# Four gated layers on one core: moving work off VectorE in layer 1 attention, and a reordered layer 3

### What does this kernel compute?

```
x = x + tanh(g_xattn[i]) * attention_i(layernorm(x), ctx or mask)
x = x + tanh(g_ffn[i])   * ffn_i(layernorm(x))
```

```
scores = maximum(q @ k.T / sqrt(8) + mask, float32 lowest)
a_scores = tanh(gate) * softmax(q @ a_k.T / sqrt(8))
out = (softmax(scores) @ v + a_scores @ a_v) @ Wo
```

```
scores = softmax(xf @ gate_w.T)           # 64 experts
topk_w, topk_idx = top_k(scores, 6)       # each expert takes 64 tokens at most, in order
routed = sum over the six of w * (silu(g) * u) @ down
shared = (silu(xf @ sg.T) * (xf @ su.T)) @ sd
y = routed + shared
```

### What does the change do?

Three parts.

1. Layer 1 attention. The maxima stay float32 until they are turned: PE turns the 128x32 float32 tile, ACT copies the turned 32x128 rows out of PSUM twice (as bfloat16, the high part, and as float32), POOL subtracts, ACT makes the middle part, POOL the low part, and SP sends when the low part is there. The mask clamp goes from DVE to POOL, in the same half steps. The output sum goes from DVE to ACT (a scaled copy out of the bank, which frees it) and POOL (the addition into x, one half step later). All of `dve_split_top`, `dve_mask` and `dve_add` leaves DVE.
2. Layer 3 attention. `pe_rank` moves behind the transposition, one head of the output projection moves from the second range to the first, the routing of block 12 moves from the end of block 14's steps to behind the addition in block 15's first, and the first stages of the shared expert for block 0 move from after the loop into its last steps (with other banks).
3. The tail. ACT normalises blocks 8 to 15 for the shared expert (scale and shift, the shifts made in one DVE instruction), PE adds four of the six routed rows and DVE two, and the combination of blocks 0 to 7 comes one iteration later.

```diff
@@ l1_attention
-    top_rest = mem.f32(H1)
-    top_part = [mem.bf16(3 * H1) for _ in range(2)]
-    top_row = [mem.bf16(P, 96) for _ in range(2)]
+    top_full, top_rest = mem.f32(P, H1), mem.f32(P, H1)
+    top_row = [[mem.bf16(P, H1) for _ in range(3)] for _ in range(2)]
+    y_t = mem.f32(D)
...
     def pe_turn_top(b):
-        pe.wait_ge(*top_split.at(b + 1))
+        pe.wait_ge(*a_maxed.at(4 * b + 4))
         pe_take_pro(top_kept, b + 1)
-        pe.transpose(pro_bank.bitcast(BF16)[0:96, 0:P], top_part[b % 2], m.ident_bf).then_inc(*top_turned.up())
+        pe.transpose(pro_bank[0:H1, 0:P], top_t[b % 2], m.ident).then_inc(*top_turned.up())
...
     def pe_project_out(b):
-        pe_take_pro(x_done, b + 1)
+        pe_take_pro(proj_read, b + 1)
...
-                if (u + AHEAD) % 4 == 3:
-                    dve_split_top((u + AHEAD) // 4)
...
+        if b:
+            act.wait_ge(*top_left.at(b))
+        act.activation(top_row[b % 2][0], pro_bank[0:H1, 0:P], ACT.Copy).then_inc(*top_hi.up())
+        act.activation(top_full, pro_bank[0:H1, 0:P], ACT.Copy).then_inc(*top_kept.up())
+
+    def act_mid_top(b):
+        act.wait_ge(*top_left.at(b + 1))
+        act.activation(top_row[b % 2][1], top_rest, ACT.Copy).then_inc(*top_mid.up())
+
+    def act_projected(b):
+        act.wait_ge(*projected.at(b + 1))
+        if b:
+            act.wait_ge(*x_done.at(b))
+        act.activation(y_t, pro_bank[:, 0:D], ACT.Copy, scale=m.gates[:, 1:2]).then_inc(*proj_read.up())
...
-        for at, i, work in ((-3, 0, act_keep_top), (-1, 0, act_values), (5, 1, act_keep_top), (8, 1, act_values)):
+        for at, i, work in ((-3, 0, act_keep_top), (-2, 0, act_mid_top), (-1, 0, act_values), (5, 1, act_keep_top), (6, 1, act_mid_top), (8, 1, act_values),
+                            (19, 0, act_projected), (30, 1, act_projected)):
...
+    def pool_rest_top(b):
+        pool.wait_ge(*top_hi.at(b + 1))
+        pool.wait_ge(*top_kept.at(b + 1))
+        pool.tensor_tensor(top_rest, top_full, top_row[b % 2][0], ALU.subtract).then_inc(*top_left.up())
+
+    def pool_lo_top(b):
+        pool.wait_ge(*top_mid.at(b + 1))
+        pool.tensor_tensor(top_row[b % 2][2], top_rest, top_row[b % 2][1], ALU.subtract).then_inc(*top_lo.up())
...
+        for at, i, work in ((-6, 0, pool_mask), (-3, 0, pool_rest_top), (-2, 0, pool_lo_top), (2, 1, pool_mask), (5, 1, pool_rest_top), (6, 1, pool_lo_top),
+                            (20, 0, pool_add), (31, 1, pool_add)):
...
     def sp_send_top(b):
-        sp.wait_ge(*top_kept.at(b + 1))
+        sp.wait_ge(*top_lo.at(b + 1))
@@ l3_attention
-            if r == 1 and 3 <= b <= NB + 2:
-                pe_rank(b - 3)
...
             if 1 <= u <= NU:
                 pe_turn(u - 1)
+            if r == 1 and 3 <= b <= NB + 2:
+                pe_rank(b - 3)
             if 1 <= b <= NB:
-                pe_project_out(b - 1, *((0, 3), (3, 7), (7, 10), (10, H3))[r])
+                pe_project_out(b - 1, *((0, 4), (4, 7), (7, 10), (10, H3))[r])
...
+            if u == NU - 2:
+                shared.pe_turn(0)
+            if u == NU - 1:
+                shared.pe_up(0)
...
+                if b == NB - 1:
+                    dve_route_top(b - 3)
...
-            if r == 3 and 2 <= b < NB - 1:
+            if r == 3 and 2 <= b < NB - 2:
                 dve_route_top(b - 2)
@@ l3_experts
-            for k in range(3):
-                last = pe.matmul(sd_bank[b][:, 0:D], m.ident, g_t[b][:, k], start=False, stop=k == 2)
+            for k in range(4):
+                last = pe.matmul(sd_bank[b][:, 0:D], m.ident, g_t[b][:, k], start=False, stop=k == 3)
...
+    def dve_shared_late():
+        for b in range(FIRST, NB + 3):
+            if FIRST + 1 <= b <= NB:
                 dve_shared_gate(b - 1)
-            if lo >= FIRST and b - lo - 1 in range(FIRST):
-                dve_combine(b - lo - 1)
-            if b >= lo + 3:
-                if lo >= FIRST:
-                    dve_combine_rest(b - 3)
+            if b - FIRST - 2 in range(FIRST):
+                dve_combine(b - FIRST - 2)
+            if b >= FIRST + 3:
+                dve_combine_rest(b - 3)
                 dve_shared_add(b - 3)
...
+    def act_shared_norm(b):
+        act.wait_ge(*shift_ready.at(1))
+        act.wait_ge(*s_turned.at(b - 1))
+        act.activation(sx_t[b % 2], m.X[b], ACT.Identity, bias=route.shift[:, b:b + 1], scale=route.norm[b][:, 1:2]).then_inc(*s_norm.up())
```

More of the change, by code:

```diff
@@ L1863, in dve_adapter_max @@
         dve.wait_ge(*a_scored.at(n + 1))
+        if s == 0 and b >= 2:
+            dve.wait_ge(*top_turned.at(b - 1))
         dve.tensor_reduce(top_t[b % 2][:, 8 * s:8 * s + 8], split_cols(adapter_bank, 8), AXX, ALU.max, negate=True).then_inc(*a_maxed.up())
-    def dve_split_top(b):
-        top, chain = top_t[b % 2], m.chain
-        hi, mid, lo = (top_part[b % 2][:, H1 * i:H1 * i + H1] for i in range(3))
-        dve.wait_ge(*a_maxed.at(4 * b + 4))
-        if b >= 2:
-            dve.wait_ge(*top_turned.at(b - 1))
-        dve.tensor_copy(hi, top).then_inc(*chain.up())
-        dve.wait_ge(*chain.now())
-        dve.tensor_tensor(top_rest, top, hi, ALU.subtract).then_inc(*chain.up())
-        dve.wait_ge(*chain.now())
-        dve.tensor_copy(mid, top_rest).then_inc(*chain.up())
-        dve.wait_ge(*chain.now())
-        dve.tensor_tensor(lo, top_rest, mid, ALU.subtract).then_inc(*top_split.up())
     def dve_normalise(n):
@@ L1907, in dve_pro_slot @@
                 work(pair)
-        for at, i, work in ((-6, 0, dve_mask), (2, 1, dve_mask), (19, 0, dve_add), (30, 1, dve_add)):
-            pair = in_pair(g, at)
-            if pair is not None:
-                work(2 * pair + i)
     def dve_program():
@@ L2037, in pool_shift, with pool_mask, pool_add @@
         pool.tensor_tensor(d3, d3, mx.unsqueeze(2).broadcast_to([P, 4, S]), ALU.add).then_inc(*shifted_pool.up())
+    def pool_rest_top(b):
[5 more added lines that the diff above has]
+        pool.tensor_tensor(top_row[b % 2][2], top_rest, top_row[b % 2][1], ALU.subtract).then_inc(*top_lo.up())
+    def pool_mask(b):
+        pool.wait_ge(*mask_in[b % 2].at(16 * (b // 2 + 1)))
+        pool.tensor_scalar(mask_t[b % 2], mask_t[b % 2], LOWEST, None, ALU.max).then_inc(*mask_ready.up())
+    def pool_add(b):
+        pool.wait_ge(*proj_read.at(b + 1))
+        pool.tensor_tensor(m.X[b], m.X[b], y_t, ALU.add).then_inc(*x_done.up())
     def pool_roots(pair):
@@ L2053, in pool_pro_slot @@
                 pool_lo(3 * pair + i)
+        for at, i, work in ((-6, 0, pool_mask), (-3, 0, pool_rest_top), (-2, 0, pool_lo_top), (2, 1, pool_mask), (5, 1, pool_rest_top), (6, 1, pool_lo_top),
+                            (20, 0, pool_add), (31, 1, pool_add)):
+            pair = in_pair(g, at)
+            if pair is not None:
+                work(2 * pair + i)
     def pool_program():
@@ L3196, in __init__ @@
     def __init__(self, m, mem):
-        self.norm = [mem.f32(2) for _ in range(NB)]
+        self.norms = mem.f32(2 * NB)
+        self.norm = [self.norms[:, 2 * b:2 * b + 2] for b in range(NB)]
+        self.shift = mem.f32(NB)
         self.slot = [mem.f32(8).bitcast(U32) for _ in range(NB)]
@@ L3444, in pe_program @@
         pe_project_out(last, 12, H3)
-        shared.pe_turn(0)
         shared.pe_turn(1)
-        shared.pe_up(0)
         pe_rank(last - 1)
@@ L3651, in dve_program @@
                 dve_query_sums(b // 2 + 1)
+            if u == NU - 3:
+                shared.dve_norm(0)
             if 1 <= u <= NU:
@@ L3666, in dve_program @@
         dve_route_slots(last - 2)
-        dve.wait_ge(*route.norm_kept.at(NB - 1))
-        shared.dve_norm(0)
+        shared.dve_norm(1)
         dve_route_max(last - 1)
-        shared.dve_norm(1)
+        shared.dve_gate(0)
         dve_route_top(last - 1)
@@ L3675, in dve_program @@
         dve_route_norm(last)
-        shared.dve_gate(0)
         shared.dve_norm(2)
@@ L3779, in act_program @@
                 act_keep_x(b // 2 + 2)
+            if u == NU - 1:
+                shared.act_keep(0)
         last = NB - 1
         act_keep_e(NU - 1)
+        shared.act_tanh(0)
         act_route_keep(last - 1)
         act_route_exp(last - 1)
-        shared.act_keep(0)
         shared.act_keep(1)
-        shared.act_tanh(0)
         shared.act_tanh(1)
@@ L3918, in l3_experts @@
     x_bank, up_bank, h_bank, down_bank = ([m.bank(2 * i), m.bank(2 * i + 1)] for i in range(4))
-    sx_bank = [m.bank((0, 4)[b % 2] if b < FIRST else b % 2) for b in range(NB)]
+    sx_bank = [m.bank((4, 0)[b % 2] if b < FIRST else b % 2) for b in range(NB)]
     su_bank = [m.bank((5, 6)[b % 2] if b < FIRST else 2 + b % 2) for b in range(NB)]
@@ L4052, in dve_shared_norm @@
         s = route.norm[b]
+        dve.wait_ge(*route.norm_kept.at(b + 1))
         if b >= 2:
```

48 lines of the change are left out of this document (22 added, 26 removed).

### What does the profiler show before the change?

How to read it: one execution, slowest core, us unless ns; L and a number is a source line. 1 busy time by engine, 2 the same in 40 slices (tenths; PEclk the granted TensorE clock), 3 DMA queues, 4 the chain that set the end, 5 groups by cost and what they waited for, 6 DMA issues and landing times.

```text
span 2047.0 us, 35070 instructions
## 1 busy us (share of the span) xinstructions
PE 1745.3 (85%) x12205; PEld 1189.2 (58%) x12205; DVE 1452.9 (71%) x3568; ACT 926.9 (45%) x2158; POOL 681.9 (33%) x799
## 2 busy tenths in 40 slices
PE   6888889969987888888787777787999999987897
PEld 2444444637656667767575555455667667666454
DVE  8888873624489999999747888854576676666547
ACT  2666663204326666666544555333444444433241
POOL 3221110176833333332234454120133323322340
PEclk7999999989998998998988899798999999999898
DMA  4344422049754333333014543009000000030767
GB/s 105 97 119 95 95 53 79 11 142 357 246 152 85 74 74 75 75 74 67 31 56 103 143 124 85 16 29 312 1 22 31 31 8 3 13 93 1 222 219 298
DMA packets 180429, 200.34 MB, mean 98 GB/s; under 512 B 86500, under 2 KB 150129, under 8 KB 176928
## 3 DMA queue, kind: packets, MB, share of 16 engines
q1 hardware_dynamic: 161920, 155.92, 28.2%
q0 software_dynamic: 15168, 41.54, 5.7%
q10 hardware_dynamic: 3168, 0.66, 0.2%
HBM read 131.88 MB, written 75.44 MB: 101 GB/s over the span
## 4 chain that ended last, share of the span: by engine, by line
PE 49%; DVE 33%; issue 8%; ACT 6%; DMA 2%; POOL 2%; ACTq 1%; SPq 0%; DVEq 0%; POOLq 0%
PE psum L3371 4%; PE psum L3297 3%; PE psum L389 3%; PE psum L3364 3%; DVE sbuf L537 3%; DVE sbuf L1857 2%; PE psum L1029 2%; PE psum L1302 2%; DVE sbuf L1864 2%; PE psum L352 2%; ACT sbuf L3729 2%; PE psum L3346 2%; PE psum L1321 2%; PE psum L2195 1%; PE psum L374 1%
## 5 line engine op out<-in xcount | busy, mean ns | idle before, releaser
L3729 ACT ACTIVATE sbuf<-psum,sbuf 128x128 f32<-128x128 f32 x256 | 113.7, 454 | 179.5 <-DVE sbuf L3543 179.5
L537 DVE TENSOR_REDUCE sbuf<-psum 128x2 f32<-128x512 f32 x256 | 164.8, 684 | 32.4 <-PE psum L352 31.2
L1980 ACT ACTIVATE sbuf<-psum 128x512 f32<-128x512 f32 x256 | 139.7, 597 | 105.5 <-PE psum L1732 91.4
L190 POOL TENSOR_TENSOR sbuf<-sbuf 128x1 f32<-128x1 f32 x128 | 72.6, 569 | 312.3 <-DVE sbuf L182 312.2
L681 ACT ACTIVATE sbuf<-psum 128x1024 f32<-128x1024 f32 x128 | 130.6, 1023 | 44.0 <-PE psum L374 37.1
L3371 PE MATMUL psum<-sbuf 128*128 128x256 f32 x512 | 124.1, 386 | 8.4 <-DVE sbuf L3561 8.4
L3818 POOL DMA_INDIRECT l_slot_inputs<-sbuf x96 | 95.1, 991 | 102.0 <-DVE sbuf L3614 77.0
L352 PE MATMUL psum<-sbuf 112*128 112x256 bf16 x512 | 105.5, 291 | 21.3 <-DVE sbuf L537 16.4
L3297 PE MATMUL psum<-sbuf 128*128 128x256 f32 x512 | 115.8, 379 | 0.8 <-ACT sbuf L3693 0.8
L3297 PEld LDWEIGHTS psum<-sbuf 128*128 128x128 f32 x512 | 96.1, 190 | 20.5 <-issue 8.8
L3371 PEld LDWEIGHTS psum<-sbuf 128*128 128x128 f32 x512 | 93.9, 193 | 19.9 <-issue 8.5
(11 more groups left out here) (425 smaller groups left out, 4507.2 us busy)
## 6 DMA issues: line engine op xcount, KB each, us to landing
l_pair_outputs<-sbuf SPq DMA_DIRECT2D x24, 512.0 KB, 6.7
sbuf<-in_l_gu_pairs SPq DMA_DIRECT2D x32, 384.0 KB, 6.5
sbuf<-l_pair_outputs SPq DMA_DIRECT2D x16, 768.0 KB, 15.4
sbuf<-l_q_parts SPq DMA_DIRECT2D x16, 384.0 KB
l_q_parts<-sbuf SPq DMA_DIRECT2D x64, 96.0 KB, 2.2
sbuf<-l_q_parts SPq DMA_DIRECT2D x32, 192.0 KB
l_k_parts<-sbuf SPq DMA_DIRECT2D x64, 96.0 KB, 2.2
sbuf<-l_k_parts SPq DMA_DIRECT2D x32, 192.0 KB
```

Of the source, the lines that this page charges most:

```text
L537: dve.tensor_reduce(top3[:, 2 * hp:2 * hp + 2, c], score_bank[v % 2].rearrange("p (j t) -> p j t", j=2), AXX, ALU.max, negate=True).then_i ...
L1980: act.activation(e_t[i % 4][:, h * BANK:(h + 1) * BANK], turn_bank[:, h * BANK:(h + 1) * BANK], ACT.Exp).then_inc(*exped.up())
L3729: last = act.activation(e_t[u % 3][:, j * P:(j + 1) * P], score_bank[:, j * P:(j + 1) * P], ACT.Exp, bias=mt[:, j:j + 1], scale=rq[:, lo + ...
```

### How long did it take before?

| | us |
|---|---|
| median of three runs | 2049.73 (2047.9 to 2052.89) |
| the profiled execution | 2048.53 |
| its span, first to last instruction | 2047.0 |

### Faster or slower?

Run time went down by 2.0%.

The changed kernel takes **2006.8 us** in the median of eight runs (2003.86 to 2012.12), against 2048.81 for the kernel before beside them: ratio 0.9803, with an interval of 0.9783 to 0.9823, so 36 to 44 us less. Measured once more at the end of the study, beside other runs of before, it took 2013.34 against 2042.95: ratio 0.9851 (0.9831 to 0.9871), 26 to 34 us less. The two intervals don't meet; the middle of both is about 35 us. What set the two apart, the chip or something else, isn't known. The forecast was 2012.5, a gain of 37 for the profiled execution. The profiled execution took 2008.92 us, its span is 2007.6.

The account below looks back on a forecast made before the run. VectorE (DVE) was taken to bound layer 1 attention, with PE next. Layer 1 -31, layer 3 attention -3.5 and the tail -2.5 gave -37: 2048.5 to 2011.5, plus 1.2 for the median, 2012.5 us; forecast 2005 to 2022, range 1999 to 2031.

Parts of the forecast that it names:

- the split is worth 1.57 us a block: Layer 1 attention: start-to-start time DVE saves in each of 16 blocks by losing the four-step split of the maxima.
- The pair period: Layer 1 attention: time after which two batch blocks repeat, 51.65 us before, forecast near 47; over 49 would refute the forecast.
- -36: Layer 1 attention: us DVE saves by losing split, mask clamp and output sum, 2.27 us in each of 16 blocks.
- the +4 for new waits: Layer 1 attention: 4 us of new DVE waits, added while DVE keeps the 10 us it already waits.
- The transfer of the top rows: Layer 1, odd blocks: PE may wait for SP's later send of the top rows; 0.3 us in 8 blocks.
- The odd blocks' ACT copy: Layer 1: ACT's middle copy waits 2.5 us for POOL's remainder; costed at nothing, or 20 us if cover fails.
- the cover: Layer 1, odd blocks: PE's adapter key projection and values come first, so its next transposition arrives after ACT has finished.
- The slower rival: Layer 1: the relay stops the ring, ACT's middle copy waits 3.4 us uncovered in every block; about 2078 us, chance 0.06.
- Its point of decision: Layer 1: uncovered wait past which the slower rival decides, 42 / 16 = 2.6 us a block.
- POOL blocks DVE: Rival, layer 1: one in two of 64 added POOL operations collides with DVE at 574 ns, losing 18 us; 2030, chance 0.07.
- Layer 3 attention, -3.5: Layer 3 attention: rank matmuls -0.5, block 12's routing moved -3, early shared block -1 with +1; range 0 to -9.
- The tail, -2.5: Last stretch: PE's last matmuls end at 2041.9 us where they had ended at 2044.6; between +1 and -6.

Follow-up runs that it names:

- e5: Kernel before with only the split of the maxima moved to ScalarE and POOL, clamp and sum left on VectorE; 2023.79 us against 2047.24, ratio 0.9882.
- e10: Changed kernel with six dependent 128x64 POOL additions ahead of each block's remainder of the maxima; 2055.27 us against 2042.95 before, ratio 1.0063.
- e11: Changed kernel with odd blocks' middle and low parts half a step later, tail loads reordered, VectorE's share ahead of its whole combination; 2020.61 us.
- e6: Kernel before with only the shared expert's first block pulled into layer 3 attention's last two steps; 2046.02 us against 2047.24, ratio 1.0000.
- e1: Kernel before with only the layer 1 attention part of the change; 2014.74 us against 2046.64, ratio 0.9848.
- e3: Kernel before with only the tail part of the change; 2045.48 us, ratio 1.0001.
- e2: Kernel before with only the layer 3 attention part of the change; 2041.25 us, ratio 0.9970.
- e7: Changed kernel with 12 extra 128x256 matmuls on TensorE while it waits for the load of block 8; 2010.19 us, ratio to before 0.9811.

### Why was the prediction right, and where it was not?

**DVE bounds layer 1, and the split is worth 1.57 us a block.** Shown for the kernel before. e5 gave 24.7 us for the 25.1 of the term, and the stage as a whole 31.8 (28.5 to 34.9 against the 413.0 of before) for the 31 forecast. The pair period is 47.4 us where it said 47. Where the price holds is narrower than the sum had it. In the middle of the stage a pair got 4.6 us shorter (51.6 to 47.0 over five pairs) for the 2 x 2.27 = 4.54 of the forecast, but the first seven steps of the adapter maxima got hardly shorter if at all (30.2 us before, 28.9 to 31.9 in the six profiles): by these figures 14 blocks of the 16 pay. So -36 was some 4 us too much, the +4 for new waits was too much as well, and the two cancel. PE's granted clock rose from 0.92 to 0.97; what that gave by itself no run separates.

**The waits.** "I let DVE keep the 10 us that it waits and add 4 us of new ones" was too high: DVE waits 7.2 us for the adapter scores. The transfer of the top rows was priced at 2.4, PE waits 4.6 - 1.0 = 3.6 more.

**The odd blocks' ACT copy is late and costs nothing.** The first half is right: from the fifth block on the wait is there in odd blocks only, mostly 3.54 us where I had worked out 2.5. The second half came out in size and not in reason, and its reason, the cover, is the step that failed. I had said that I would be wrong if ACT's wait for POOL stood on the chain that ended last, and it does. Its price in the changed kernel is next to nothing, by the 4.6 of 4.54 above. But that isn't because there is cover to spare: the relay runs level with DVE, and e10 shows that the next us is paid nearly in full. What the wait costs by itself stays open, since e11 took it away and made others.

**The slower rival** was nearer than 0.06 says. Its mechanism and its place were right, and the size of the wait wasn't; e10 is that rival, at 2055.27 beside 2042.95. Its point of decision was put at 2.6 us of uncovered wait a block; e10, with some 2.4 us a block added, lost 42.

**POOL blocks DVE.** The rival's mechanism is in the trace, its price isn't. The cast at 841.66 of the earlier trace rows lasts until 842.65, and this row of before stands under it:

```profile
841.57 1.04 POOL L2037 TENSOR_TENSOR sbuf<-sbuf 128x512 f32<-128x512 f32 x1
```

It ends at 842.61. In 14 of 15 casts a POOL instruction was under way and the cast ended 0.04 us behind it; the one with POOL idle took 0.18. In the changed kernel the multiplication that closes a step keeps its 291 ns at the least and 543 at the most, 300 in the mean against 312 before: POOL's new work doesn't meet it. In e10 it does, 358 in the mean, so the rival lies only a little further on. By the rule of the Trainium skill (SBUF — State Buffer, Who interferes with whom) a DVE cast in its fast mode and GpSimd shut each other out for a whole instruction, and the trace agrees. I used that rule against the change. It spoke as much for it: three quarters of the cast's 755 ns were POOL's, and the change took the instruction away that paid them.

**Layer 3 attention, -3.5.** The early shared block brought nothing (e6) for the -1 forecast. Block 15 gained 3.3 us for the 3 forecast: 1.94 of waits (3.79 to 1.85), and 1.37 of clock (2.90 for six records against 1.53). The waits are the edit's. The clock's part is in part luck: at the same place, behind the same 3.79 us and with block 15 routed as before, the six records took 1.72, 1.53, 1.95 and 2.90 us in e1, e3, e5 and e6. In the profile of e2 the clock also stayed up behind the last addition, which no step of mine had; its -6 has an interval that just reaches 3.5. Over all profiles the part is worth 3.5 (524.3 to 520.8).

**The tail, -2.5, brought nothing.** The step that failed is one term: after the hole I gave a slow clock 1.3 us as the far end of the range and nothing in the sum. It is 2.5 (e7), and the slow records come in every profile that has this hole. The load of block 8 came 13.9 us after the tail's first turn, where the forecast had 14.6; the rest is that the last blocks shed their turn and their up-projection later than I had counted (34.0 us from the load to PE's end, against 30.7 forecast, 2.5 of them the clock).

**The sum** came out right, 37 against about 35 (40 and 30 on the two occasions), and some of that is luck, as misses of opposite sign stand in it: in layer 1 4 us too much gained and 4 too much waited, 2.5 too much for the tail, and up to 3 too little for layer 3 where the clock stays up.

### What carries over to other kernels?

When work leaves the engine that bounds a stage, price it from start to start and then look for the first chain that will be level with it: here the sum was right, and yet the next us in the relay is paid nearly in full. A price read in the middle of a stage holds there; its first steps may not pay it. A relay over three engines should be judged by who stands ahead of it on each queue (here two roots on POOL) and by when its result is sent, since both ends have their price. And where the bounding engine's gain ends in a wait for a load, move the load or keep TensorE at work in the wait, or part of the gain goes into the clock.

### What did the runs show of the hardware?

- A DVE cast, clamp or multiplication out of SBUF that meets a POOL addition isn't slowed in proportion: it ends just behind it. The cast of 128x32 took 0.18 us alone and 0.99 behind a POOL addition of 128x512; the clamp of 128x128 took 0.22 and 0.72, and ended 0.08 us behind POOL's. So the cost of such an instruction is set by what POOL does, and it can pay to move it off DVE even where it is tiny.
- After standstills of about 7 us the granted clock fell to its lower level each time. After 3.8 us it fell in some executions and not in others, at the same place and behind the same wait: in e6 six records took 1.53 us in block 14 and 2.90 in block 15, before 2.90 in both, in e3 1.53 in block 15.

```profile
1831.83 1.53 PE L3371 MATMUL psum<-sbuf 128*128 128x256 f32 x6 [3.79 <-DVE sbuf L3563]
1858.49 2.90 PE L3371 MATMUL psum<-sbuf 128*128 128x256 f32 x6 [3.79 <-DVE sbuf L3563]
```

- The same two kernels, compared on two occasions, gave ratios of 0.9803 and 0.9851 with intervals that don't meet. An interval of runs on one occasion is narrower than the truth. A stage's length in the traces can be the finer measure (412.7 to 413.5 us in five kernels), but not always: with the layer 1 part the same stage gave 378.1 to 384.5 in six.
